# Feed-forward of a fused attention and MLP layer: second input block later and in halves, one weight part in three pieces, attention's banks awaited one by one

## The diff under test

The second input block (`fx_load(1)`) is issued in two halves after the stores of tiles 10 and 11, and no longer as one load after that of tile 4; its mixing on VectorE moves from steps 8 to 11 to steps 12 to 15. All input blocks are now loaded as two halves, so that their semaphore counts 32. Part 5 of the projection weights is loaded in three pieces: half after the store of tile 61, a quarter after that of tile 62, and the last quarter where all of it was loaded before. TensorE waits for banks 2, 3, 6 and 7, which attention used last, each just before the first product that writes to it.

```diff
@@ product @@
-                    t.wait_ge(wpj_in[j], 16)
+                    t.wait_ge(wpj_in[j], 48 if j == 5 else 16)
@@ pe_program @@
         t.wait_ge(mul_set, N_PAIR)
-        for b in LATEST:
-            t.wait_ge(fl_ev[fsem(LATEST[b][0])], fcount(LATEST[b][0]) + 1)
+        def piece_out(bank_):
+            last = LATEST[bank_][0]
+            t.wait_ge(fl_ev[fsem(last)], fcount(last) + 1)
         for n in range(N_FC + N_PJ):
             if n < N_FC and n % 16 == 0:
-                t.wait_ge(fx_in[n // 16 % 2], 16 * (n // 32 + 1))
+                t.wait_ge(fx_in[n // 16 % 2], 32 * (n // 32 + 1))
...
             if n >= 2:
                 t.wait_ge(c21_set, n - 1)
+            else:
+                piece_out(4 * n + 2)
             product(n, 2)
             if n >= 2:
                 t.wait_ge(c12_set, n - 1)
+            else:
+                piece_out(4 * n + 3)
             product(n, 3)
@@ dve_program: x_mix part 0, and the loop over the tiles @@
-                v.wait_ge(fx_in[sp % 2], 16 * (sp // 2 + 1))
+                v.wait_ge(fx_in[sp % 2], 32 * (sp // 2 + 1))
...
-            if n % 16 in (8, 9, 10, 11):
+            if n in (12, 13, 14, 15):
+                x_mix(1, n - 12)
+            elif n >= 16 and n % 16 in (8, 9, 10, 11):
@@ sp_program @@
-            if n == 4:
-                fx_load(1)
+            if n in (10, 11):
+                fx_load(1, n - 10)
...
             if n in (15, 31):
-                fx_load(n // 16 + 2)
+                fx_load(n // 16 + 2, 0)
+                fx_load(n // 16 + 2, 1)
...
+            if n == 61:
+                wpj_load(5, 0, 2)
+            if n == 62:
+                wpj_load(5, 2, 3)
         q.wait_ge(fp_ps[6], N_FC)
-        wpj_load(5)
+        wpj_load(5, 3, 4)
         wpj_load(6)
```

More of the change, by code:

```diff
@@ L1959, in sp_program, with fx_load @@
     def sp_program(q):
-        def fx_load(sp):
-            q.dma_start(out=xraw[sp % 2].rearrange("p t k q -> p t (k q)"),
-                        in_=xnT[8 * sp:8 * sp + 8].rearrange("t p n -> p t n")).then_inc(fx_in[sp % 2], 16)
+        def fx_load(sp, half):
+            q.dma_start(out=xraw[sp % 2][:, 4 * half:4 * half + 4].rearrange("p t k q -> p t (k q)"),
+                        in_=xnT[8 * sp + 4 * half:8 * sp + 4 * half + 4].rearrange("t p n -> p t n")).then_inc(
+                            fx_in[sp % 2], 16)
         def wfc_load(g):
@@ L1966, in wfc_load, with wpj_load @@
                         in_=wfcd[:, 3584 * g:3584 * (g + 1)]).then_inc(wfc_in[g], 16)
-        def wpj_load(j):
-            q.dma_start(out=wpj[j].rearrange("p d k q -> p (d k q)"),
-                        in_=wpjd[:, 8192 * j:8192 * (j + 1)]).then_inc(wpj_in[j], 16)
+        def wpj_load(j, d0=0, d1=4):
+            q.dma_start(out=wpj[j][:, d0:d1].rearrange("p d k q -> p (d k q)"),
+                        in_=wpjd[:, 8192 * j + 2048 * d0:8192 * j + 2048 * d1]).then_inc(wpj_in[j], 16)
         def h_store(n):
@@ L2117, in item @@
                     q.wait_ge(qk_ps, N0[15])
-                    fx_load(0)
+                    fx_load(0, 0)
+                    fx_load(0, 1)
                 elif j < 4:
```

## What the kernel has to compute

```python
x  = L0_attn_hidden                     # (16, 2048, 1024) f32
xn = layernorm(x)
s  = xn + global_latent_attn(rmsnorm(xn)) + ...local attention...
h  = gelu(xn @ fake_quant8(W_fc).T + b_fc + 2 * (xn @ A_fc.T) @ B_fc.T)      # to 4096
h  = h @ fake_quant8(W_proj).T + b_proj + 2 * (h @ A_proj.T) @ B_proj.T      # to 1024
x  = x + s * silu(h)
```

## Where the time went without the edit

| what | value |
|---|---|
| three runs | 2323.22, 2345.74, 2375.98 us; median 2345.74 |
| profiled execution, its own time | 2321.55 us |
| its span (slowest core, core 4) | 2320.0 us; the cores 2288.4 to 2320.0 us |
| busy over the span | PE 93%, VectorE 69%, ScalarE 59%, GpSimd 29% |
| granted TensorE clock, die 0 / die 1 | 0.979 / 0.974 |
| first layer on TensorE | 1510.63 to 1911.5 us |
| projection on TensorE | 1906.3 to 2304 us |
| granted clock 1570 to 1580 us / 1930 to 1940 us | 0.84 / 0.66; 1.00 in the other stretches looked at |
| DMA moved, 1540 to 1570 us | 257, 284, 322 GB/s |
| DMA moved, 1920 to 1940 us | 303, 304 GB/s |
| one VectorE add out of a bank (L1748) | 690 ns |
| input block load, 2 MB (median of 4) | 12.4 us from issue to landing |
| projection weight part, 2 MB (median of 7) | 9.1 us |

### One profiled run, no edit

How to read it: one execution, slowest core, us unless ns; L and a number is a source line. 1 busy time by engine, 2 the same in 40 slices (tenths; PEclk the granted TensorE clock), 3 DMA queues, 4 the chain that set the end, 5 groups by cost and what they waited for, 6 DMA issues and landing times.

```text
span 2320.0 us, 46576 instructions; the slowest of 8 cores (2288.4 to 2320.0 us)
## 1 busy us (share of the span) xinstructions
PE 2152.9 (93%) x14257; PEld 985.1 (42%) x14257; DVE 1590.1 (69%) x2327; ACT 1375.6 (59%) x2002; POOL 673.2 (29%) x1023
## 2 busy tenths in 40 slices
PE   2479999999999999989999999999999998999997
PEld 1234433344444344445554555444444443444443
DVE  4687789897887545588777877456556564665664
ACT  4566687887588889947776676645555551011010
POOL 8221111113111015658777687600000000111111
PEclk9687899999999999999999999999999999999998
DMA  5441447864344314555445456675332557656553
GB/s 181 111 131 65 146 133 219 245 208 116 95 117 132 107 43 150 159 153 166 131 145 153 139 153 178 177 242 168 114 127 82 186 205 246 194 185 212 193 188 134
DMA packets 165535, 361.28 MB, mean 156 GB/s; under 512 B 21968, under 2 KB 78304, under 8 KB 162352
## 3 DMA queue, kind: packets, MB, share of 16 engines
q1 hardware_dynamic: 149808, 306.38, 42.0%
q0 software_dynamic: 14400, 47.72, 7.1%
q10 hardware_dynamic: 1088, 4.20, 0.5%
HBM read 237.66 MB, written 124.78 MB: 156 GB/s over the span
## 4 chain that ended last, share of the span: by engine, by line
PE 73%; DVE 9%; issue 7%; ACT 5%; DMA 4%; POOL 1%; DVEq 0%; ACTq 0%; SPq 0%; POOLq 0%
PE ps L1082 15%; PE ps L1076 15%; PE ps L830 8%; PE ps L994 8%; PE ps L885 7%; PE ps L1011 7%; PE ps L1021 5%; PE ps L854 2%; ACT arena L1151 2%; PE ps L869 1%; PE ps L814 1%; PE ps L963 1%; DVE arena L1595 1%; PE ps L932 1%; DMA arena<-hd 1%
## 5 line engine op out<-in xcount | busy, mean ns | idle before, releaser
L1151 ACT ACTIVATE arena<-ps 128x1024 bf16<-128x1024 f32 (+2 forms) x768 | 722.9, 977 | 176.3 <-PE ps L994 143.8
L1871 POOL TENSOR_SCALAR_AFFINE_SELECT arena<-arena 128x256 bf16<-128x256 bf16 x512 | 254.4, 508 | 732.9 <-ACT arena L1151 732.3
L1748 DVE SCALAR_TENSOR_TENSOR arena<-ps,arena 128x512 f32<-128x512 f32 x416 | 281.8, 690 | 197.8 <-ACT arena L1334 129.3
L1076 PE MATMUL ps<-arena 128*128 128x512 f16 x1792 | 394.5, 380 | 4.9 <-ACT arena L1347 3.3
L1082 PE MATMUL ps<-arena 128*128 128x512 f16 x1792 | 390.3, 381 | 6.3 <-DMA arena<-wpjd 4.6
L1011 PE MATMUL ps<-arena 128*64 128x512 bf16 (+2 forms) x1984 | 302.9, 339 | 25.2 <-DVE arena L1554 16.4
L994 PE MATMUL ps<-arena 64*128 64x512 bf16 (+2 forms) x1984 | 270.4, 331 | 28.3 <-ACT arena L1151 24.4
L1021 PE MATMUL ps<-arena 128*64 128x512 bf16 (+3 forms) x1664 | 292.9, 364 | 0.0
L1082 PEld LDWEIGHTS ps<-arena 128*128 128x128 f16 x1792 | 175.5, 98 | 220.7 <-issue 12.1
L1076 PEld LDWEIGHTS ps<-arena 128*128 128x128 f16 x1792 | 172.6, 98 | 226.6 <-issue 26.8
L885 PE MATMUL ps<-arena 128*128 128x512 bf16 x1024 | 257.9, 386 | 4.5 <-DVE arena L1632 4.5
(11 more groups left out here) (153 smaller groups left out, 2646.8 us busy)
## 6 DMA issues: line engine op xcount, KB each, us to landing
arena<-W_fc SPq DMA_DIRECT2D x64, 512.0 KB, 4.5
arena<-W_proj SPq DMA_DIRECT2D x64, 512.0 KB, 5.1
hd<-arena SPq DMA_DIRECT2D x64, 512.0 KB, 3.3
arena<-hd SPq DMA_DIRECT2D x16, 2048.0 KB, 8.5
arena<-x SPq DMA_DIRECT2D x32, 512.0 KB, 5.3
arena<-x POOLq DMA_DIRECT2D x32, 512.0 KB, 5.8
out<-arena POOLq DMA_DIRECT2D x31, 512.0 KB, 6.5
arena<-wfcd SPq DMA_DIRECT2D x16, 896.0 KB, 8.7
```

The lines of the kernel that those rows point to most:

```text
L1076: i = t.matmul(out_bank, wfc[g][:, j, k, :], x_moving(sp, j, k), start=(j < 4 and k == 0), stop=(k == 3), skip_group_check=(j >= 4))
L1151: s_.activation(ptb[n % N_PT][:, :, q0:q1], ps[:, 1024 * j:1024 * (j + 1)].rearrange("p (h q) -> p h q", h=2)[:, :, q0:q1], AF.Exp, scale= ...
L1748: v.scalar_tensor_tensor(dst, product_bank, 1.0, a, ALU.bypass, ALU.add).then_inc(sem_, 1)
L1871: i = p.affine_select(out=ap, in_=ap, pattern=[[0, 2], [1, 128]], compare_op=ALU.is_ge, fill=0.0, base=0, channel_multiplier=-1)
```

## A guess before measuring

TensorE bounds the feed-forward half, so only idle gaps or slow clock next to three places count; -1.5 -4.9 +8.5 -6.3 = -4.2 us, giving 2340 us, range 2314 to 2362 us.

## On the chip

Run time went up by 0.54%.

| | before | changed |
|---|---|---|
| median of 23 runs each | 2326.04 us | 2346.41 us |
| span of the profiled execution | 2320.0 us | 2326.6 us |
| busy: PE, VectorE, ScalarE | 93, 69, 59% | 93, 68, 59% |

The changed kernel is slower: the ratio is 1.0054, 95% interval 1.003 to 1.0078, about 12.6 us on the time of before. The ratio leaves out runs with one die slowed and runs over 1.5% above the fastest of their own kernel, which is why it is smaller than that of the medians.

A forecast was written before the change was run, and what follows sets the result against it.

The forecast's parts named there:

- Start: Start of the feed-forward half: waiting bank by bank lets products 0 and 1 run meanwhile, 1.5 us saved.
- Old stop at tile 8: Second input block issued after tile 4: TensorE's 3.30 us stand and 1.6 us of slow clock go, 4.9 us saved.
- New stops: Late second half: 4.9 us idle at tile 14, 2.0 us at tile 16, 1.6 us clock dip; 8.5 us added.
- Projection: Entry to the projection: with 1.5 MB of weights moved ahead, the rest lands 6 us sooner, 6.3 us saved.

The follow-up runs named there:

- second measurement: The changed kernel run once more without edit, against the kernel before on the same chip: ratio 1.0021 (0.998 to 1.0062); untouched cores 2304.9 us, 5.2 us longer.

## Afterwards

### Why the prediction was wrong, and where

The forecast was 4.2 us faster, as the sum of four terms. The kernel became 0.54% slower (0.3 to 0.78%). The waits that the forecast named were all there; three of its four sizes were off, all in one direction: the gains were too large and the cost too small.

Main cause: the second half of the input block comes too late for VectorE, which works through its operations in order. It stands 9.72 us for that half on the slowest core, and with it stands the add that frees the accumulator bank of TensorE's tile 14, so TensorE idles 8.3 us there on average. With the block moved alone, the kernel was slower than before (ratio 1.0026, 1.0003 to 1.0049), and 9.5 us longer on the cores with a mean granted clock of at least 0.972. With the block alone put back in the changed kernel, it was 0.33% faster than before (ratio 0.9967, 0.9947 to 0.9988), 5.1 us on those cores. With the two halves issued two tiles sooner and nothing else touched, it was 0.23% faster (0.9977, 0.9967 to 0.9988).

The forecast had +3.6 us for the moved block (4.9 saved, 8.5 added), where the block alone cost 9.5; and -7.8 us for the rest, where the rest gave -5.1. The first miss alone turns the sign, the second does not.

How long TensorE took for the stretches in question shows where. All are us from one matmul to another, means of the eight cores, each from one profiled execution in which no core was at clock 0.81 in the feed-forward (the changed kernel in its second measurement):

| stretch | before | changed | block put back | block moved alone |
|---|---|---|---|---|
| tile 8 to tile 14 | 40.1 | 36.5 | 39.6 | 36.5 |
| tile 14 to tile 17 | 18.3 | 32.8 | 18.4 | 31.4 |
| tile 17 to tile 40 | 141.7 | 140.5 | 141.8 | 140.5 |
| projection, start to product 1 of its second block | 37.4 | 36.5 | 35.8 | 39.2 |
| the 172 matmuls behind that | 39.0 | 38.5 | 38.0 | 38.3 |

- Start, 1.5 us saved by waiting for the banks one by one: right. The 1.58 us of idle time are gone on every core.
- Old stop at tile 8, 4.9 us saved: too much. Its 3.30 us of idle time and 1.6 us of slow clock were read off the slowest core. Over all eight the idle time was 0 to 5.91 us, mean 2.5, and with the slow clock behind it the stretch became 3.6 us shorter.
- New stops, 8.5 us added: too little, and the term that failed. The stretch became 14.4 us longer. For the idle time at tile 14 the sum had 4.9 us; it measured 7.4 to 9.5, mean 8.3. The sum counts from the end of tile 11's last product, 1563.3 us on core 5 (36 matmuls of 0.216 us before TensorE stops at 1571.08). The store of tile 11, behind which the half is queued, came 4.0 us after that mark and not 2.6, a gap that had been taken from the first store of all. The 1 MB half landed in 6.70 us and not 5. The adds took 3.3 us and not 2.8. From the mark until TensorE went on it was 15.9 us, and the sum had 12.7. But the items that it names (2.6, 5, 1.24 and 2.8) make only 11.6, so about 1 us of the miss was covered by luck. The slow clock between the two stops cost 2.6 us (48 matmuls in 12.95 us on average, 10.4 at full clock) and not 1.6. The stop at tile 16 was 2.29 us, 2.0 forecast. Behind it the clock fell once more on five of the eight cores (in the first profile on four of the six that were not at 0.81), 1.9 us each, for which the sum had no term.
- Projection, 6.3 us saved: too much, and the second term that failed. From the first matmul of the projection to product 1 of its second block took 37.4 us before and 36.5 after, 0.9 us saved; the weight pieces by themselves saved 1.6 us with the block at its old place (37.4 to 35.8) and 2.7 us with the block late (39.2 to 36.5). The last hidden store took 5.6 to 8.1 us on the cores of the kernels with weight pieces ahead of it, and 3.1 to 4.3 us in those without. The second hidden block waits for that store. It landed 29.9 us after the projection's start on core 5, and 32.2 us before on core 4, so 2.3 us sooner, where the forecast had 6; and on core 5 the product that had waited for it then ran at granted clock 0.50, the lower of the two levels (1.2 of 2.4 GHz), 6.3 us for 16 matmuls that take 3.5 at full clock. Why the late input block makes this stretch 1.8 us longer (37.4 to 39.2) stays open.

That the store would come later than 2.6 us after its mark stood in the profile of before, in the queue's timeline: the stores of tiles 4 and 5 come 3.4 us after theirs (1545.3 and 1551.3 us).

```profile
1548.61 0.37 SPq L1977 DMA_DIRECT2D hd<-arena  x1
...
1554.79 0.37 SPq L1977 DMA_DIRECT2D hd<-arena  x1
```

With the measured terms the sum is -1.6 - 3.6 + 14.4 - 0.9 = +8.3 us. Two stretches that the forecast did not look at came out 1.2 and 0.5 us shorter, for a reason that was not looked for, which leaves +6.6 us between these two executions. Over all runs of the second measurement the cores with a mean granted clock of at least 0.972 came out 5.2 us longer than before. The forecast that the time stays within 2% held.

For the 1 MB half the Trainium skill has a row of its own: "DMA: Bandwidth & Descriptors", section "Bandwidth", measures 6.15 us for 1 MB, as the busy time of a load issued from GpSimd with one core at work. The 6.70 us here, from issue to landing and with eight cores at work, is near it; the eight halves of that core took 6.3 to 11.0 us, median 7.4.

The first measurement had 12.6 us against these 5. Most of that lies in which runs were set against each other. Of its 23 runs of each kernel, 15 of before took 2321 to 2328 us, mean 2325.0, and 11 of the changed one 2325 to 2336 us, mean 2330.2: 5.2 us apart. The ratio also takes in one run of before at 2305.83 us, and five of the changed kernel at 2346 to 2354 us, in which a core pair had a granted clock of 0.952 to 0.954, where one stretch at 0.81 leaves about 0.965. The two runs of before at 2345.74 and 2346.33 us are not in it, as they lie over 1.5% above its fastest. With these two the ratio of the means is 1.0044. The ratio of the second measurement, 1.0021 (0.998 to 1.0062), fits 5 us as well.

What stays open is whether the change makes such clock stretches more frequent: runs at 2346 to 2354 us were 6 of 17 in the changed kernel and 2 of 18 before, leaving aside those above 2360 us, too few to tell. In the profiled execution one core pair ran at clock 0.81 for 161 us right behind the new stop. But an equal stop left the other six cores at full clock, and so did one of 18.2 to 20.2 us on eight cores, made by holding VectorE longer. That the stop brings such a stretch was not shown.

### What to carry to other kernels

A load that waits behind a store in an in-order queue starts when the store's inputs are ready, not when its own buffer is free. Count from there to the first in-order consumer, and read the store's delay from its steady state, not from its first instance: it was 2.6 us for the first store, 3.4 us some tiles on, and 4.0 us where it mattered. If the consumer is an engine that also frees the accumulators, give the load more than its landing time; here two tiles sooner brought the stop from 8 us to under 2, and one tile was not tried. Prefetches put ahead of the last stores delay whatever reads those stores back: here the last store took 5.6 to 8.1 us in place of 3.1 to 4.3, and of 6.3 us expected between 0.9 and 2.7 came. A stop that differs from 0 to 5.9 us between cores that run the same program is not to be read off the slowest of them.

### What the runs showed of the hardware

Granted clock 0.81 came on the two cores of a pair at once and lasted 158 to 161 us each time, short drops to 0.50 included. The profiles hold four such stretches. Three began at 155 us, in attention: on cores 4 and 5 of the kernel before, on cores 2 and 3 of the changed kernel, and on cores 2 and 3 of the one with VectorE held longer. There core 4 of the kernel before had stopped for 2.7 us at most in the 50 us ahead. The fourth began at 1585 us on cores 4 and 5 of the changed kernel, behind a stop of 8.1 to 8.4 us. The Trainium skill, "TensorE: Matmul & The Clock Gate", Part 1 on the clock gate, tells of a peak-current limit of 13/16 of the clock that takes a whole die once three of its cores run dense matmuls. The level agrees with the 0.81; the reach does not: cores 6 and 7, on the same die as 4 and 5, were at 1.00 at the time, so here it was a pair and not the die.

Behind stops of 7.4 to 9.5 us the next 48 matmuls lost 2.6 us on average, and behind stops of 18.2 to 20.2 us they lost 2.2 us: the loss behind a stop did not grow with its length.
